# Attention and a mixture of experts on one core: each token through its two experts only, sorted through memory

### Which function is being tuned?

```python
att = jnp.where(causal, jnp.einsum('bhqd,bhkd->bhqk', q, k) / math.sqrt(8), -jnp.inf)
probs = jax.nn.softmax(att, axis=-1)
fire = jax.nn.sigmoid(st * (probs - thr))
mod = probs * (fire + lk * (1.0 - fire))
mod = mod / (jnp.sum(mod, axis=-1, keepdims=True) + 1e-08)
x = _layernorm(x + jnp.einsum('bhqk,bhkd->bhqd', mod, v) @ W_proj + b_proj)
t = x @ W_in + b_in
probs = jax.nn.softmax(t @ W_gate + b_gate, axis=-1)
topv, topi = jax.lax.top_k(probs, 2)
route = zeros.at[tokens, topi].set(topv / jnp.sum(topv))
mid = jax.nn.relu(jnp.einsum('nd,edh->neh', t, W1) + b1)      # W1: 8 x 128 x 512
eout = jnp.einsum('neh,ehd->ned', mid, W2) + b2               # W2: 8 x 512 x 128
x = _layernorm(x + jnp.einsum('ne,ned->nd', route, eout) @ W_out + b_out)
```

### What does the change do?

- Tokens of a set of batches (0 and 1, 2 and 3, 4 and 5, 6, 7) are sorted by expert into tiles of 128 places. A set of two batches has 23 tiles, a set of one 15, 99 in all; that is enough for any split of the tokens, and every tile is computed.
- New per batch: the hidden rows are made token by token (then transposed for the gate). New per set: ranks are counted by small matmuls, and VectorE turns them into places, expert numbers and weights. GpSimd writes every row of 128 values to memory twice, at its two places, with an indirect DMA for each 128 rows (8 per batch).
- Per tile: SyncE reads the expert's number into a register and loads that expert's 592 KB of weights (a ring of 4); TensorE makes 4 up and 4 down matmuls of 128x128 in float32; VectorE does the relu and adds the bias row. The sorted rows are loaded and transposed four tiles at a time. The results go to memory.
- Per batch: 8 indirect DMAs gather each token's two rows, GpSimd weighs and adds them (3 operations of 512 columns), and a transpose and the output projection follow.
- Tiles are placed every 5 steps for the sets of two, every 3 for the third set, every 2 for batch 6 and every step for batch 7. All 8 batches are unrolled; the hardware loop is gone. The layer norm's last operation is a scalar_tensor_tensor instead of a tensor_scalar. The float32r split of W1 and of the hidden values is gone.

The diff's core:

```diff
+SETS = [[0, 1], [2, 3], [4, 5], [6], [7]]
+NS = len(SETS)
+TILES = [(2 * T * len(bs) + E * (P - 1)) // P for bs in SETS]
+MOST = max(TILES)
+QUADS = [-(-n // 4) for n in TILES]
...
+WROW = DM + NC * C + NC + C
+W_UP, W_DOWN, W_NB, W_C2 = 0, DM, DM + NC * C, DM + NC * C + NC
+WRING = 4
...
+MOE_FIRST = [STEPS * 1 + 120, STEPS * 3 + 120, STEPS * 5 + 120, 510, 568]
+MOE_EVERY = [5, 5, 3, 2, 1]
+U = [MOE_FIRST[g] + MOE_EVERY[g] * i for g in range(NS) for i in range(TILES[g])]
...
+GATHER = {b: U[TILE0[g + 1] - 1] + 5 + 8 * i for g, bs in enumerate(SETS) for i, b in enumerate(bs)}
...
         qk_dram = [nc.dram_tensor(f"{n}_scratch", (B, 3, HD, H, T), BF16).ap() for n in "qk"]
-        r_dram = nc.dram_tensor("route_scratch", (B, E, NT, P), F32).ap()
+        w_dram = nc.dram_tensor("w_scratch", (E, P, WROW), F32).ap()
+        x_dram = [nc.dram_tensor(f"x_scratch{n}", (MOST * P, C), F32).ap() for n in range(2)]
+        o_dram = [nc.dram_tensor(f"o_scratch{g}", (TILES[g] * P, C), F32).ap() for g in range(NS)]
...
+            def load_expert(k):
+
+                g = TILE_SET[k]
+                sp.wait_ge(s_slots, g + 1)
+                if k == 0:
+                    sp.wait_ge(s_wrow, 16 * (E + 3))
+                if k >= WRING:
+                    sp.wait_ge(s_osl, k - WRING + 1)
+                e = sp.value_load(eid[0:1, g % 2, k - TILE0[g]:k - TILE0[g] + 1], min_val=0, max_val=E - 1)
+                sp.dma_start(wr[:, k % WRING, :], w_dram[bass.ds(e, 1), :, :].rearrange("o p w -> (o p) w"))\
+                    .then_inc(s_wl[k % WRING], 16)
...
-                        sp.dma_start(rb[:, e, :], r_dram[it - 1, e].rearrange("n t -> (n t)").partition_broadcast(P))\
-                            .then_inc(s_rb[e // 2], 16)
...
-                    for lag in (1, 2):
-                        for p in pieces_at(step + STEPS * lag - MIDP_LAG) if (post, tail)[lag - 1] else []:
-                            if p % 2:
...
-                                if p % (2 * NC) == 1:
-                                    pool.wait_ge(s_rb[p // (2 * NC)], upto(it, lag, 32, 32))
-                                g.tensor_tensor(mid[:, p % MIDRING, :], mid[:, p % MIDRING, :], rb[:, p // NC, :], ALU.mult)\
-                                    .then_inc(s_midg, 1)
...
+                    d = s - STEPS * bs[-1] - SCATTER_AT
+                    if 0 <= d < 2 * len(bs):
...
+                            for j in range(2):
+                                g.indirect_dma_start(
+                                    out=x_dram[m % 2][:, :],
+                                    out_offset=bass.IndirectOffsetOnAxis(ap=slots[:, m % 2, j, t:t + 1], axis=0),
+                                    in_=hrow[:, bs[t // NT] % 2, t % NT, :], in_offset=None).then_inc(s_scat[m % 2], 16)
...
+                    m = SET_OF[b]
+                    if s == GATHER[b]:
...
+                            pool.wait_ge(s_z, b - 1)
+                        for t in range(NT):
+                            for j in range(2):
+                                tt = NT * SETS[m].index(b) + t
+                                g.indirect_dma_start(
+                                    out=og[:, b % 2, j, t, :], out_offset=None, in_=o_dram[m][:, :],
+                                    in_offset=bass.IndirectOffsetOnAxis(ap=slots[:, m % 2, j, tt:tt + 1], axis=0))\
+                                    .then_inc(s_gat[b % 2], 16)
+                    if s == GATHER[b] + Z_LAG:
+                        t0 = NT * SETS[m].index(b)
+                        pool.wait_ge(s_gat[b % 2], gathered(b))
+                        for j in range(2):
+                            g.tensor_tensor(og[:, b % 2, j, :, :], og[:, b % 2, j, :, :],
+                                            wts[:, m % 2, j, t0:t0 + NT].unsqueeze(2).to_broadcast([P, NT, C]),
+                                            ALU.mult).then_inc(s_zw, 1)
+                        pool.wait_ge(s_zw, 2 * b + 2)
+                        if b:
+                            pool.wait_ge(misc_filled, USE["zT", b - 1])
+                        g.tensor_tensor(z[:, :, :], og[:, b % 2, 0, :, :], og[:, b % 2, 1, :, :], ALU.add)\
+                            .then_inc(s_z, 1)
+                    if s == GATHER[b] + POW2_LAG:
+                        pool.wait_ge(s_var[1], b + 1)
...
+                    if name == "xg":
+                        n = P * len(QUAD_TILES[i])
+                        act.wait_ge(misc_filled, USE["xg", i])
+                        if i >= 2:
+                            act.wait_ge(s_up, QUAD_TILES[i - 2][-1] + 1)
+                        a.activation(xgT[:, i % 2, 0:n], misc[:, 0:n], ACT.Identity, bias=vcol[:, PIECES + 2:PIECES + 3])\
+                            .then_inc(misc_emptied, 1)
...
-
-                                dve.wait_ge(s_rb[p // (2 * NC)], upto(it, lag, 32, 32))
-
-                            dve.wait_ge(s_down, upto(it, lag, PIECES, p - MIDRING + 1))
-                            v.scalar_tensor_tensor(mid[:, p % MIDRING, :], up_bank(it, lag, p), nb1[:, p:p + 1],
-                                                   rb[:, p // NC, :], ALU.max, ALU.mult).then_inc(s_mid, 1)
...
+                    ins = v.bn_stats(bn[which][:, n, :], res[which][:, n, :])
...
+            def layernorm_apply(dst, which, b, done):
+                dve.wait_ge(s_rstd[which], b + 1)
+                for n in range(NT):
+                    ins = v.scalar_tensor_tensor(dst[:, n, :], res[which][:, n, :], mv[which][:, n, 0:1],
+                                                 rstd[which][:, n:n + 1].to_broadcast([P, C]), ALU.subtract, ALU.mult)
+                ins.then_inc(done, 1)
...
+            def give_places(m):
+
+                n = NT * len(SETS[m])
+                dve.wait_ge(misc_filled, USE["pos", m])
...
+                    dve.wait_ge(s_down, TILE0[m - 1])
+                total = misc[:, E * n:E * (n + 1)]
+                link(v.tensor_tensor(past[:, :, 0:n], total.unsqueeze(2).to_broadcast([P, E, n]),
+                                     edges[:, 0:n].unsqueeze(1).to_broadcast([P, E, n]), ALU.is_gt))
+                link(v.tensor_reduce(ntile[:, :], past[:, :, 0:n], AX.X, ALU.add))
+                link(v.tensor_tensor(tprod[:, :, :], ntile[:, :].unsqueeze(1).to_broadcast([P, E, E]),
+                                     upto_e[:, :, :], ALU.mult))
...
+                v.tensor_scalar(eid[:, m % 2, 0:TILES[m]], eidf[:, 0:TILES[m]], float(E - 1), None, ALU.min)
+                link(v.tensor_reduce(slotf[:, :, 0:n], pick[:, :, 0:n, :], AX.X, ALU.add))
+                v.tensor_copy(slots[:, m % 2, :, 0:n], slotf[:, :, 0:n]).then_inc(s_slots, 1)
+                link(v.tensor_tensor(both(pick), both(isr), twice(route[:, 0:n, :]), ALU.mult))
+                link(v.tensor_reduce(wts[:, m % 2, :, 0:n], pick[:, :, 0:n, :], AX.X, ALU.add))
...
+                for k in range(TILE0[NS]):
+                    if s == U[k] + 1:
+                        dve.wait_ge(s_up, k + 1)
+                        if k >= MIDRING:
+                            dve.wait_ge(s_down, k - MIDRING + 1)
+                        v.tensor_tensor(mid[:, k % MIDRING, :, :], upbank[:, :].rearrange("p (c t) -> p c t", c=NC),
+                                        wr[:, k % WRING, W_NB:W_C2].unsqueeze(2).to_broadcast([P, NC, P]), ALU.max)\
+                            .then_inc(s_mid, 1)
+                    if s == U[k] + 3:
+                        q = TILE_QUAD[k]
+                        dve.wait_ge(s_down, k + 1)
+                        if k == QUAD_TILES[q][0] and q >= 2:
+                            dve.wait_ge(s_ost[q % 2], 16 * stores_by(q - 2))
+                        v.tensor_tensor(osl[:, q % 2, k - QUAD_TILES[q][0], :], dnbank[:, 0:C],
+                                        wr[:, k % WRING, W_C2:WROW], ALU.add).then_inc(s_osl, 1)
...
-                    for n, (i, j) in enumerate(((0, 0), (0, 1), (1, 0))):
-                        last = t.matmul(up_bank(it, lag, p), w1p[i][:, e, P * c:P * (c + 1)], hTp[j][:, :],
-                                        start=(n == 0), stop=(n == 2))
-                    last.then_inc(s_up, 1)
...
-                    last = t.matmul(dnbank[:, :], w2s[:, p, :], mid[:, p % MIDRING, :], start=False, stop=(p == PIECES - 1))
-                    last.then_inc(s_down, 1)
...
+            def count_places(m):
+
+                n = NT * len(SETS[m])
+                misc_free("pos", m)
+                pe.wait_ge(s_picked, SETS[m][-1] + 1)
+                first = 2 * NT - n
+                t.matmul(misc[:, 0:E * (n + 1)], before[:, :], picked[:, first:, :].rearrange("p n e -> p (n e)"),
+                         start=True, stop=False)
+                for i in range(n):
...
+            def up(k):
+                g, q = TILE_SET[k], TILE_QUAD[k]
+                i = k - QUAD_TILES[q][0]
+                pe.wait_ge(s_wl[k % WRING], 16 * (k // WRING + 1))
+                if i == 0:
```

(169 more changed lines are left out.)

965 lines of the change are left out of this document (440 added, 525 removed).

### What does the profiler show before the change?

How to read it: one execution, slowest core, us unless ns; L and a number is a source line. 1 busy time by engine, 2 the same in 40 slices (tenths; PEclk the granted TensorE clock), 3 DMA queues, 4 the chain that set the end, 5 groups by cost and what they waited for, 6 DMA issues and landing times.

```text
span 1027.9 us, 19453 instructions
## 1 busy us (share of the span) xinstructions
PE 875.6 (85%) x5273; PEld 550.4 (54%) x5273; DVE 701.2 (68%) x1798; ACT 694.7 (68%) x1702; POOL 603.4 (59%) x752
## 2 busy tenths in 40 slices
PE   2676777998898988888998988899888988898896
PEld 1445444665565655555555555555555655565553
DVE  2676876778767776868758677777767777763432
ACT  3796977887676768676677777677677777662211
POOL 3674645766566656656567656667476755562242
PEclk9998987999999999999999999999999999999998
DMA  2701103100211003210030003110031002000200
GB/s 78 219 16 44 31 26 99 47 27 27 83 48 53 5 23 98 56 28 26 6 124 26 28 26 98 35 50 26 1 114 41 17 26 87 23 1 1 83 10 11
DMA packets 38889, 47.93 MB, mean 47 GB/s; under 512 B 5820, under 2 KB 25479, under 8 KB 38791
## 3 DMA queue, kind: packets, MB, share of 16 engines
q1 hardware_dynamic: 38790, 46.95, 15.3%
HBM read 38.39 MB, written 8.52 MB: 46 GB/s over the span
## 4 chain that ended last, share of the span: by engine, by line
PE 55%; DVE 20%; issue 14%; ACT 8%; POOL 1%; DVEq 1%; ACTq 0%; SPq 0%; POOLq 0%
PE dnbank L984 15%; PE upbank L971 11%; PE tbank L921 8%; PE misc L934 6%; PE sbank L1001 5%; ACT ering L672 4%; DVE modt L723 4%; DVE nmax L862 4%; ACT tring L600 2%; PE sbank L971 2%; DVE mid L787 2%; PE sbank L1003 2%; PE misc L944 2%; DVE osb L762 1%; DVE t L762 1%
## 5 line engine op out<-in xcount | busy, mean ns | idle before, releaser
L486 POOL TENSOR_TENSOR ering<-ering,rden 128x512 f32<-128x512 f32 (+3 forms) x512 | 358.5, 722 | 332.6 <-DVE rden L713 332.4
L672 ACT ACTIVATE ering<-sbank,nmax 128x512 f32<-128x512 f32 (+3 forms) x512 | 268.0, 527 | 92.5 <-DVE nmax L862 80.1
L600 ACT ACTIVATE tring<-tbank,hb,hs 128x512 f32<-128x512 f32 (+1 forms) x384 | 263.5, 709 | 84.7 <-PE tbank L921 71.2
L862 DVE TENSOR_REDUCE nmax<-sbank 128x1 f32<-128x512 f32 (+3 forms) x512 | 237.5, 485 | 117.7 <-PE sbank L1003 116.0
L723 DVE SCALAR_TENSOR_TENSOR modt<-tring,ha,tbank 128x512 f32<-128x512 f32 (+1 forms) x384 | 249.2, 649 | 76.3 <-ACT tring L600 63.8
L984 PE MATMUL dnbank<-mid,w2s 128*128 128x512 f32 x512 | 269.0, 608 | 2.7 <-DVE mid L787 1.6
L921 PE MATMUL tbank<-ident,ering 128*128 128x128 f32 x1280 | 209.4, 282 | 0.2 <-POOL ering L486 0.2
L1001 PE MATMUL sbank<-kstack,qstack 128*128 128x512 bf16 (+3 forms) x512 | 145.1, 316 | 71.6 <-ACT ering L672 50.8
L971 PE MATMUL upbank<-hTh,w1h 128*128 128x512 f32 x224 | 171.6, 766 | 32.5 <-DVE mid L787 19.3
L513 POOL TENSOR_TENSOR mid<-mid,rb 128x512 f32<-128x512 f32 x128 | 163.1, 1274 | 57.5 <-ACT mid L611 57.5
L921 PEld LDWEIGHTS tbank<-ident,ering 128*128 128x128 f32 x1280 | 148.8, 146 | 32.4 <-issue 9.6
(11 more groups left out here) (126 smaller groups left out, 813.5 us busy)
## 6 DMA issues: line engine op xcount, KB each, us to landing
rb<-route_scratch SPq DMA_DIRECT2D x64, 256.0 KB, 3.8
qstack<-q_scratch SPq DMA_DIRECT2D x192, 32.0 KB
q_scratch<-qpart SPq DMA_DIRECT2D x24, 128.0 KB, 2.4
k_scratch<-kpart SPq DMA_DIRECT2D x24, 128.0 KB, 2.3
kstack<-k_scratch SPq DMA_DIRECT2D x32, 96.0 KB
xa<-L_attn_x SPq DMA_DIRECT2D x8, 256.0 KB, 3.0
kstack<-k_scratch SPq DMA_DIRECT2D x32, 64.0 KB
rb<-L_ffn_W SPq DMA_DIRECT2D x1, 2048.0 KB, 14.5
```

Source lines behind the costliest of these rows:

```text
L486: g.tensor_tensor(e, e, rden[:, h % ERING, i:i + 1].to_broadcast([P, w]), ALU.mult).then_inc(s_prob, 1)
L600: a.activation(tring[:, n % TRING, 0:w], tbank[:, c, 0:w], ACT.Tanh, bias=hb[:, h:h + 1], scale=hs[:, h:h + 1]).then_inc(s_tanh, 1)
L672: a.activation(ering[:, h % ERING, P_OFF[q]:P_OFF[q] + w], sbank[:, (CHUNKS * h + Q_BANK[i]) % 2, Q_COL[i]:Q_COL[i] + w], ACT.Exp, bias=nm ...
L862: v.tensor_reduce(nmax[:, h % ERING, i:i + 1], sbank[:, (CHUNKS * h + Q_BANK[i]) % 2, Q_COL[i]:Q_COL[i] + w], AX.X, ALU.max, negate=True). ...
```

### What were the times without the change?

| what | value |
|---|---|
| time, median of three | 1026.79 us |
| the profiled execution's span | 1027.9 us |
| busy: PE / DVE / ACT / POOL | 875.6 / 701.2 / 694.7 / 603.4 us |
| first and last exponential of attention | in 25 to 50 us / in 900 to 925 us |
| chain that ended last: PE / DVE / issue / ACT | 55% / 20% / 14% / 8% |
| DMA: moved, mean rate | 47.93 MB, 47 GB/s |

### What did the forecast say?

TensorE, busy 89% of the steady stretch, was taken as the limit before, VectorE after at 84 us per batch. Attention ending near 763 us plus a 137 us tail gave 900 us, range 830 to 990.

### Did it help?

Change in run time: +12.4%.

The changed kernel took 1154.81 us (median of four runs, 1153.81 to 1156.51) where the kernel before took 1028.11: 1.124 times as long, 95% interval 1.121 to 1.127. The profiled execution has a span of 1152.0 us (before: 1027.9).

The account below looks back on a forecast made before the run.

Parts of the forecast that it names:

- TensorE would be relieved by the smaller expert work: Steady stretch of attention: 58 us of pieces go, tiles cost 26, transposes and counting some 4; TensorE about 72 us per batch.
- VectorE would take 84 us per batch and become the longest: Attention: VectorE loses 16 relus of 0.75 us, gains 12.4 tiles of about 0.95 us and the places, from 82 us.
- An indirect DMA was put at an estimated 1.2 us: GpSimd in attention: 16 indirect DMAs per batch, priced by no row, estimated at 1.2 us each.
- GpSimd's sum of 73 us per batch: Attention: GpSimd drops 16 products of 1.27 us, takes three as long and 16 indirect DMAs; 73 us, below VectorE's 84.
- the way to the other side: Indirect DMAs holding GpSimd 4 us each, 118 us per batch, ahead of normalisation: about 1090 us; slower by over 1% had 0.13.
- The busiest engine would reach 88% and a batch 94 us: Attention: at 88% for the busiest engine a batch takes about 94 us, so attention ends near 763 us instead of 922.
- The tail would have 137 us: After attention, 106 us before: own chain behind batch 6's tiles 50, scatter 13, fifteen tiles 40, gather through store 34.
- The 91%: Share the busiest engine reached in the kernel before where no pieces ran; basis for the 88% forecast.

### Why was the prediction wrong?

The change was forecast at 900 us, 830 to 990, and took 1154.8; it was slower where faster was given 83 in 100.

The main cause of the measured outcome: the change puts 128 indirect DMAs, 8 to 16 at a time, into GpSimd's ordered list, in front of the normalisation that attention waits for, and also in a row into the tail. Each holds GpSimd for 1.26 us, 161 us in all, and they cost 119 us, 86 in attention and 33 in the tail: with the same 128 transfers issued as plain DMAs by SyncE the kernel took 1035.9 us instead of 1154.8. Leaving those plain DMAs in place and putting 142 us of additions, whose result nothing reads, into GpSimd's list brought 86 us back, 73 in attention and 13 in the tail. So in attention it is the holding of GpSimd, not the way of the data; of the tail's 33 us, 20 did not come back and are not shown to be holding.

Point by point:

- TensorE would be relieved by the smaller expert work. That held, at a smaller size. In attention its busy time fell from 777 to 637 us, where 28 us per batch, 224 in all, had been forecast. A tile's eight matmuls took 2.1 us in the tail at full clock (1.13 to 1.16 for up, 0.91 to 1.06 for down), 1.78 had been forecast. Over all 99 tiles it was 2.38 us (121.4 + 113.8 us), at a granted clock of 0.84 on the average, where the kernel before had 0.97.
- VectorE would take 84 us per batch and become the longest. Its operations had the forecast size (0.69 + 0.29 us per tile, 0.95 forecast), and the whole was 621 us over attention, 78 per batch. Part of that is the layer norms' last operation, 27.8 us in all where it took 49.2; whether its new form has a part in that is not shown, as the rows at the end tell.
- An indirect DMA was put at an estimated 1.2 us; it took 0.96 and 0.30 of gap. No row of the kernel before priced it, so that the price was right was luck. The step that used it failed: GpSimd's sum of 73 us per batch was set against VectorE's 84, found smaller, and dropped. The sum over a batch says nothing of a list in which 16 DMAs stand within 4 steps and a normalisation is due every 1.6 us. GpSimd was busy for only 57% of attention, and TensorE waited 88 us for it. The prediction named GpSimd's ordered list as the way to the other side, but only for DMAs of 4 us each; at 1.26 us each the outcome was worse than the 1090 us it gave for that case.
- The busiest engine would reach 88% and a batch 94 us, attention ending near 763 us. Attention ended at 950. With GpSimd's DMAs taken away it still ended at 863, with the busiest engine at 74%: 100 of the 187 us missing have another cause. Of these, most lie in the pace: even between the bursts, from 575 to 750 us of the changed kernel, the busiest engine, VectorE, was busy for 140 of 175 us, 80% and not 88%, and a step took 1.61 us, 103 us for the 64 steps of a batch (without GpSimd's DMAs 1.63). Nine us more in each of eight batches make, as an estimate, some 70 us. The 91% were read where neither a layer norm, a gate nor an expert ran, and carried over to whole batches that hold these chains too; that waits in them are what lowers the share is likely, but no run isolates it. Of the 100 us the copies at the start explain some 6 (with them moved to batch 1 the last exponential came 6.5 us earlier, and the kernel took 1146.1 us). The weight loads explain none (with them cut to 16 columns attention ended at 954 us). The rest was not isolated.
- The tail would have 137 us; it had 202. From the end of attention to the load of batch 7's sorted rows passed 113 us (1063 - 950), where 50 + 13 had been forecast. That stretch holds batch 6's tiles, three gathers and batch 7's own chain, one behind the other in ordered lists. The fifteen tiles and their load took 60, where 40 had been forecast. The rest took 29, where 34 had been forecast. Taking the DMAs off GpSimd made the tail 170 us, still 64 longer than before.

So the balance without GpSimd's DMAs is near nothing: attention 59 us shorter (863 against 922), tail 64 us longer. The smaller expert work bought 59 us of attention; the trip of the rows through memory, which cannot begin before the last batch's gate, stands in the longer tail. This is a reading of the stretches; no run takes the two apart. The DMAs on GpSimd come on top: 119 of the 127 us by which the change is slower.

The Trainium skill, Perfetto Trace Analysis, section Roofline, says that where matmul and memory use are both low the kernel is bound by latency, by stalls and dependencies. The trace of the changed kernel agrees: in the stalled stretch of 500 to 575 us TensorE was busy for 29 of 75 us and 53 GB/s were moved.

### What carries over to other kernels?

Where every engine runs one ordered list, a cheap operation is priced by what stands behind it: before adding to an engine that is half idle, find the operation in its list that others wait for, count how many microseconds are put in front of it at once, and compare with how far the rings let the others run ahead (here a dozen microseconds were too many). Give indirect DMAs to GpSimd only where nothing of the critical path shares its list; spreading them over the steps took 88 us of waiting down to 26 but gave back only 41 of the 119 us. When a change takes work off the busiest engine, forecast the new pace from whole periods with all their chains, not from the best stretch, and price the tail by itself, because a sort needs the last batch's result before it can start.

### What did the runs show of the hardware?

- An indirect DMA of 128 rows of 512 bytes took GpSimd 0.94 to 1.23 us (median 0.96 to memory, 0.95 from it), and in a row 0.30 us passed before the next, in both directions. The Trainium skill, Perfetto Trace Analysis, section DMA Instruction — SWDGE (GPSIMD), says that the instruction ends in the profile when the descriptors are written, not when the data has moved. The trace agrees: the gathers landed a median of 2.9 us after their issue.
- The granted TensorE clock followed the stalls. It was 0.94 between 575 and 750 us, and 0.61 and 0.59 in the stretches before and behind, where TensorE was busy for 29 and 27 of 75 us; 0.5 is the lower of its two levels (1.2 GHz of 2.4). Batch 7's first three up products, after a wait and at a granted clock of 0.52 (1066 to 1078 us), took 2.06, 2.05 and 2.04 us, the later ones 1.13 to 1.16.
- The time of the layer norm's last operation on 128x128 in float32 hung on what GpSimd did at the moment. Where GpSimd computed nothing, four of them took as long in either form, 1.12 us as a tensor_scalar (before) and 1.14 us as a scalar_tensor_tensor (after); the rows below show four that took 3.31 and 2.47 us beside GpSimd's normalisations. The averages of one, 0.82 and 0.84 us before and 0.59 and 0.40 after, mix these cases, so what the form is worth cannot be read from them. Beside an indirect DMA on GpSimd four of them took 1.17 us: it did not slow them. First the kernel before:

```profile
307.18 3.31 DVE L762 TENSOR_SCALAR osb<-res,mv,rstd 128x128 f32<-128x128 f32 x4
307.34 1.85 POOL L486 TENSOR_TENSOR ering<-ering,rden 128x512 f32<-128x512 f32 x2 [0.43 <-DVE rden L713]
...
1024.03 1.12 DVE L762 TENSOR_SCALAR osb<-res,mv,rstd 128x128 f32<-128x128 f32 x4 [1.20 <-POOL rstd L547]
```

Then the changed kernel:

```profile
143.19 2.47 DVE L823 SCALAR_TENSOR_TENSOR t<-res,mv,rstd 128x128 f32<-128x128 f32 x4
143.35 1.90 POOL L528 TENSOR_TENSOR ering<-ering,rden 128x512 f32<-128x512 f32 x2 [0.40 <-DVE rden L772]
...
543.98 1.17 DVE L823 SCALAR_TENSOR_TENSOR osb<-res,mv,rstd 128x128 f32<-128x128 f32 x4 [1.06 <-POOL rstd L622]
544.04 1.04 POOL L604 DMA_INDIRECT og<-o_scratch,slots  x1 [0.19 <-issue]
...
1148.17 1.14 DVE L823 SCALAR_TENSOR_TENSOR osb<-res,mv,rstd 128x128 f32<-128x128 f32 x4 [1.25 <-POOL rstd L622]
```
